# Expert tiles: rows transposed by VectorE in 32x32 blocks, first bias and Gelu in one ScalarE instruction

### Which function is being tuned?

```python
x = x + xattn0(layernorm(x), ctx, ctx)
x = x + ffn0(layernorm(x))          # the experts
x = x + xattn1(ctx, layernorm(x))
x = x + ffn1(layernorm(x))

def ffn0(flat):                     # flat: 4096 x 256
    logits = flat @ gate_w + gate_b
    topv, topi = lax.top_k(logits, 2)
    topw = softmax(topv)
    ...
    for e in range(8):              # w1: 256 x 1024, w2: 1024 x 256
        h = gelu(flat @ w1[e] + b1[e], approximate=False)
        acc += (h @ w2[e] + b2[e]) * routing[:, e]
```

### Which lines change?

The normed rows are written with their 256 columns permuted: column c*128+n goes to place 2n+c. From tile 2 on, the rows are loaded two tiles ahead instead of one, by four transfers for a tile, which put the 32-row blocks of a tile in place for a transpose by blocks; each piece of 64 floats (256 bytes) is a packet. VectorE transposes them in 32x32 blocks, two instructions for a tile, into a buffer in SBUF (turned), that takes the place of xT_ps. The first two tiles go through TensorE as before. VectorE's bias addition is gone: ScalarE reads h_ps and applies bias and Gelu in one instruction for each 128 of the 1024 features, as the bias is a value for each partition, so eight instructions for a tile in place of two.

```diff
+BLOCK = 32
+def interleaved(row):
+    return row.rearrange("p (n c) -> p c n", c=KC)
+def in_order_of(row):
+    return row.rearrange("p (c n) -> p c n", c=KC)
...
-    apply(lambda q: y_out[(b - 1) % 2][:, q, :], lambda q: norm2[(b - 1) % 2][:, q, :],
+    apply(lambda q: in_order_of(y_out[(b - 1) % 2][:, q, :]), lambda q: interleaved(norm2[(b - 1) % 2][:, q, :]),
           rstdb, mean_varb, rstd2_ready, norm2_ready, b - 1)
...
+        def in_parts(n, part):
+            rows = dram["slots_in"][bass.ds(n.t * SLOT_ROWS, SLOT_ROWS), part * KC * BLOCK:(part + 1) * KC * BLOCK]
+            return rows.rearrange("(i b) k -> b i k", b=BLOCK)
+        def of_part(n, part):
+            return x[n.u][part * BLOCK:(part + 1) * BLOCK].rearrange("b q (i k) -> b (q i) k", k=KC * BLOCK)
+        def transposed(n):
+            return xT_ps[:] if n.t0 < EARLY_TILES else turned
...
             # SyncE
-                n, o = b.shift(1), b.shift(-2)
+                n, o = b.shift(2), b.shift(-2)
...
-                    sp.dma_start(x[n.u][:], tiled(dram["slots_in"], n.t)).then_inc(x_loaded[n.u], 16)
+                    for part in range(PARTS):
+                        sp.dma_start(of_part(n, part), in_parts(n, part)).then_inc(x_loaded[n.u], 16)
...
             # TensorE
-                        wait(pe, pre_ready, (b.t - 1) * 2 + k + 1)
+                        wait(pe, gelu_done, (b.t - 1) * 2 + k + 1)
...
-                if has(n.t):
+                if has(n.t) and n.t0 < EARLY_TILES:
                     turn_x(n)
...
             # ScalarE
-                        act.wait_ge(pre_ready, b.t * 2 + k + 1)
-                        nc.scalar.activation(half(hidden, k), half(hidden, k), ACT.Gelu).then_inc(gelu_done, 1)
+                        act.wait_ge(h_filled, b.t * 2 + k + 1)
+                        wait(act, hT_ready, (b.t - 1) * 2 + k + 1)
+                        alone(act)
+                        for f in range(HF * k, HF * (k + 1)):
+                            bias = expert_w["b1T"][:, bass.ds(of_expert.of(b) * FC + f, 1)]
+                            last = nc.scalar.activation(hidden[:, f, :], h_ps[k][:, f % HF, :], ACT.Gelu, bias=bias)
+                        last.then_inc(gelu_done, 1)
...
             # VectorE
-            def add_b1(b, k):
...
+            def turn_x(n):
+                dve.wait_ge(x_loaded[n.u], loaded(n))
+                dve.wait_ge(xT_ready, n.t)
+                alone(dve)
+                for c in range(KC):
+                    last = nc.vector.transpose(turned[:, c, :].rearrange("p (i b) -> p i b", b=BLOCK),
+                                               x[n.u][:].rearrange("p q (i a c) -> p c (q i) a", c=KC, a=BLOCK)[:, c])
+                last.then_inc(xT_filled, 1)
...
                 if has(n.t) and n.t0 > 0:
                     places.read(n)
                     first_lo(n, 0)
+                if has(n.t) and n.t0 >= EARLY_TILES:
+                    turn_x(n)
...
-                    add_b1(b, 0)
                 if has(n.t) and n.t0 > 0:
                     first_lo(n, 1)
-                if has(b.t):
-                    add_b1(b, 1)
```

More of the change, by code:

```diff
@@ L568, in turn_norm2 @@
                         last = nc.tensor.transpose(spare[bank][:, c * SEQ + q * P:c * SEQ + (q + 1) * P],
-                                                   norm2[f % 2][:, q, c * P:(c + 1) * P], ident[:])
+                                                   interleaved(norm2[f % 2][:, q, :])[:, c], ident[:])
                 last.then_inc(filled[bank], 1)
@@ L802, in last_norm @@
                 for q in range(QT):
-                    nc.vector.tensor_scalar(norm2[f % 2][:, q, :], y_out[f % 2][:, q, :], mean_varb[:, q, 0:1], rstdb[:, q:q + 1],
+                    nc.vector.tensor_scalar(interleaved(norm2[f % 2][:, q, :]), in_order_of(y_out[f % 2][:, q, :]), mean_varb[:, q, 0:1], rstdb[:, q:q + 1],
                                             ALU.subtract, ALU.mult).then_inc(norm2_ready, 1)
@@ L2183, in experts @@
         HF = FC // 2
-        x = first_tile["x"]
+        x, turned = first_tile["x"], first_tile["turned"]
+        PARTS = P // BLOCK
         xT = [[w[:, u, :].rearrange("p (c n) -> p c n", c=KC) for u in range(2)] for w in kvT]
@@ L2196, in experts @@
         w1_hi, w1_ready = first_tile["w1_hi"], first_tile["w1_ready"]
-        h_filled, pre_ready = sem("h_filled"), sem("pre_ready")
+        h_filled = sem("h_filled")
         gelu_done, hT_hi, hT_ready = sem("gelu_done"), sem("hT_hi"), sem("hT_ready")
@@ L2211, in loaded @@
         def loaded(n):
-            return n.n * 16
+            return n.n * PARTS * 16
+        def in_parts(n, part):
[3 more added lines that the diff above has]
+            return x[n.u][part * BLOCK:(part + 1) * BLOCK].rearrange("b q (i k) -> b (q i) k", k=KC * BLOCK)
         class OfTiles:
@@ L2250, in body @@
                     alone(sp)
-                    sp.wait_ge(staged[n.u], loaded(n))
+                    sp.wait_ge(staged[n.u], n.n * 16)
                     alone(sp)
-                    sp.dma_start(x[n.u][:], tiled(dram["slots_in"], n.t)).then_inc(x_loaded[n.u], 16)
+                    for part in range(PARTS):
+                        sp.dma_start(of_part(n, part), in_parts(n, part)).then_inc(x_loaded[n.u], 16)
                 if has(o.t):
@@ L2348, in turn_x @@
             def turn_x(n):
[L2349 to L2352, removed]
+                pe.wait_ge(first_tile["gathered"][n.t0], ST * 16)
                 wait(pe, xT_ready, n.t)
@@ L2356, in turn_x @@
                     for q in range(ST):
-                        last = nc.tensor.transpose(xT_ps[:, c, q * P:(q + 1) * P], x[n.u][:, q, c * P:(c + 1) * P], const["ident"][:])
+                        last = nc.tensor.transpose(xT_ps[:, c, q * P:(q + 1) * P], interleaved(x[n.u][:, q, :])[:, c], const["ident"][:])
                 last.then_inc(xT_filled, 1)
@@ L2407, in _ @@
             routes.routed(act)
-            places = OfTiles(act, "place", PLACES)
+            routes.biases(act)
+            of_expert, places = OfTiles(act, "expert", EXPERTS), OfTiles(act, "place", PLACES)
             def half(ap, k):
@@ L2428, in body @@
                         nc.scalar.activation(w1[0][n.u][:, c, :], of_place(expert_w["w1"], c, place), ACT.Copy).then_inc(w1_hi, 1)
+                if has(b.t):
+                    of_expert.read(b)
+                if b.t0 == 0:
+                    for stored in kv_stored:
+                        act.wait_ge(stored, BATCHES // 4 * 32)
                 for k in range(2):
                     if has(b.t):
-                        act.wait_ge(pre_ready, b.t * 2 + k + 1)
-                        nc.scalar.activation(half(hidden, k), half(hidden, k), ACT.Gelu).then_inc(gelu_done, 1)
+                        act.wait_ge(h_filled, b.t * 2 + k + 1)
[5 more added lines that the diff above has]
+                        last.then_inc(gelu_done, 1)
                     if k == 0 and has(n.t):
                         act.wait_ge(xT_filled, n.t + 1)
-                        nc.scalar.activation(xT[0][n.u][:], xT_ps[:], ACT.Copy).then_inc(xT_hi, 1)
+                        nc.scalar.activation(xT[0][n.u][:], transposed(n), ACT.Copy).then_inc(xT_hi, 1)
                 if has(b.t):
@@ L2483, in body @@
                     of_expert.read(b)
-                    add_b1(b, 0)
                 if has(n.t) and n.t0 > 0:
                     first_lo(n, 1)
-                if has(b.t):
-                    add_b1(b, 1)
                 if has(n.t):
                     dve.wait_ge(xT_hi, n.t + 1)
-                    nc.vector.tensor_tensor(xT[1][n.u][:], xT_ps[:], xT[0][n.u][:].bitcast(F32), ALU.subtract).then_inc(xT_ready, 1)
+                    nc.vector.tensor_tensor(xT[1][n.u][:], transposed(n), xT[0][n.u][:].bitcast(F32), ALU.subtract).then_inc(xT_ready, 1)
                 if has(b.t):
@@ L2582, in build @@
                 "x": [mb(f"slot_x{n}", [P, ST, DIM]) for n in range(EARLY_TILES)], "w1": [mb(f"tile_w1_{s}0", [P, KC, HID], F32R) for s in ("hi", "lo")],
+                "turned": ctx_own[0][:],
                 "gathered": [sem(f"tile{n}_gathered") for n in range(EARLY_TILES)], "w1_hi": sem("tile_w1_hi"), "w1_ready": sem("tile_w1_ready"),
```

### Where does the old version spend its time?

How to read it: one execution, slowest core, us unless ns; L and a number is a source line. 1 busy time by engine, 2 the same in 40 slices (tenths; PEclk the granted TensorE clock), 3 DMA queues, 4 the chain that set the end, 5 groups by cost and what they waited for, 6 DMA issues and landing times. The chain is left out here.

```text
span 1218.4 us, 26789 instructions
## 1 busy us (share of the span) xinstructions
PE 1129.2 (93%) x9622; PEld 925.1 (76%) x9623; DVE 908.6 (75%) x1303; ACT 743.3 (61%) x983; POOL 611.8 (50%) x607
## 2 busy tenths in 40 slices
PE   3899999989899999999999999857999999999997
PEld 2566666679788999999999999745666666668886
DVE  7899999669488888878878777567888888743332
ACT  4687778856445555554555655365877887764442
POOL 3588777344686886722002000788877876002222
PEclk9999999989899999999999999956999999999999
DMA  6577766359936465523132111165656665402221
GB/s 216 202 254 249 268 237 227 132 201 355 325 127 195 142 190 167 174 100 113 43 112 69 34 52 43 55 229 185 216 196 217 208 229 183 155 28 70 69 69 35
DMA packets 121862, 194.19 MB, mean 159 GB/s; under 512 B 12208, under 2 KB 65456, under 8 KB 121648
## 3 DMA queue, kind: packets, MB, share of 16 engines
q1 hardware_dynamic: 105520, 148.57, 35.6%
q0 software_dynamic: 12656, 39.33, 10.3%
q10 hardware_dynamic: 3600, 5.12, 1.2%
HBM read 92.85 MB, written 51.12 MB: 118 GB/s over the span
## 5 line engine op out<-in xcount | busy, mean ns | idle before, releaser
L2389 PE MATMUL y_ps<-e_w,hiddenT_hi 128*128 x624 | 225.3, 403 | 1.9 <-DVE rows L2509 1.9
L2432 ACT ACTIVATE hidden<-hidden 128x1024 f32<-128x1024 f32 x78 | 82.8, 1062 | 190.6 <-DVE hidden L2470 168.1
L2372 PE MATMUL h_ps<-kvT_hi,tile_w_hi 128*128 128x256 f32 x624 | 179.2, 287 | 6.9 <-DVE kvT_lo L2492 6.9
L1673 DVE TENSOR_REDUCE neg_max<-big 128x4 fp32r<-128x1024 f32 x128 | 154.5, 1222 | 36.4 <-PE big L1397 33.8
L2372 PE MATMUL h_ps<-kvT_lo,tile_w_hi 128*128 128x256 f32 x624 | 178.5, 286 | 0.0
L2372 PE MATMUL h_ps<-kvT_hi,tile_w_lo 128*128 128x256 f32 x624 | 178.4, 286 | 0.0
L2390 PE MATMUL y_ps<-e_w,hiddenT_lo 128*128 x624 | 175.2, 281 | 0.0
L736 DVE TENSOR_REDUCE neg_max<-big 128x4 fp32r<-128x1024 f32 x128 | 155.1, 1217 | 23.3 <-PE big L485 22.0
L1567 ACT ACTIVATE probs<-big 128x1024 f32<-128x1024 f32 x128 | 130.7, 1023 | 46.2 <-PE big L1408 44.1
L644 ACT ACTIVATE probs<-big 128x1024 f32<-128x1024 f32 x128 | 130.6, 1022 | 44.3 <-PE big L496 44.2
L2498 DVE TENSOR_TENSOR hiddenT_lo<-hidden,hiddenT_hi 128x1024 fp32r<-128x1024 f32 x78 | 98.7, 1306 | 58.2 <-ACT hiddenT_hi L2443 53.7
(11 more groups left out here) (282 smaller groups left out, 2565.8 us busy)
## 6 DMA issues: line engine op xcount, KB each, us to landing
q_stack<-q_cut SPq DMA_DIRECT2D x96, 256.0 KB, 2.6
k_stack<-k_cut SPq DMA_DIRECT2D x72, 256.0 KB, 2.7
e_w<-in_L_ffn_w POOLq DMA_DIRECT2D x10, 1024.0 KB, 6.9
slots_out<-rows SPq DMA_DIRECT2D x39, 256.0 KB
slots_in<-rows POOLq DMA_DIRECT2D x37, 256.0 KB
slot_x<-slots_in SPq DMA_DIRECT2D x37, 256.0 KB
vals<-in_v_wide SPq DMA_DIRECT2D x16, 512.0 KB, 4.4
vals<-v_wide SPq DMA_DIRECT2D x16, 512.0 KB, 4.0
```

The costliest lines, as they stand in the source:

```text
L1673: nc.vector.tensor_reduce(neg_max[m % 2][:, :, :, g].rearrange("p q a -> p a q").bitcast(F32R), big[bank][:], AX.X, ALU.max, negate=True). ...
L2372: last = nc.tensor.matmul(h_ps[k][:, f % HF, :], w1[w][b.u][:, c, f * P:(f + 1) * P], xT[a][b.u][:, c, :], start=(n == 0), stop=(n == 3 * ...
L2389: nc.tensor.matmul(y_ps[q][:].rearrange("p s d -> p (s d)"), hT[0][o.u][:, f, rows], both, start=(f == 0), stop=False)
L2432: nc.scalar.activation(half(hidden, k), half(hidden, k), ACT.Gelu).then_inc(gelu_done, 1)
```

### What were the times without the change?

| | |
|---|---|
| median of 3 runs | 1220.1 us (1219.55 to 1221.68) |
| span of the profiled execution | 1218.4 us |
| TensorE (PE) busy over the span | 1129.2 us, 93% |
| VectorE (DVE) busy | 908.6 us, 75% |
| ScalarE (ACT) busy | 743.3 us, 61% |
| GpSimd (POOL) busy | 611.8 us, 50% |
| mean granted TensorE clock | 0.970 of full |
| DMA packets; under 512 B | 121862; 12208 |
| up matmuls of the expert tiles, first and last start | 315.3 and 776.0 us |

### Faster or slower?

Faster: a run takes 1.7% less time than it did.

| | before | changed |
|---|---|---|
| median, in the comparison of the two | 1219.84 us | 1200.12 us (1197.3 to 1202.22, 4 runs) |
| ratio | | 0.9831, 95% interval 0.9813 to 0.9849 |
| the profiled execution's own time, span | span 1218.4 us | 1199.93, span 1198.2 us |
| TensorE / VectorE / ScalarE busy | 1129.2 / 908.6 / 743.3 us | 1111.4 / 853.1 / 781.5 us |
| DMA packets; under 512 B | 121862; 12208 | 152055; 51872 |

The kernel is 19.7 us faster, 1.7%. Of the 20.2 us between the two spans, 17.5 have been gained when the last down matmul starts; the other 2.7 come behind it, in stages that run the same instructions. Of these, 1.8 arise at one wait of TensorE in the second attention, 0.79 us in this trace instead of 2.60; what ended it is not shown.

The account below looks back on a forecast made before the run. TensorE was taken to bound the expert stage. From 1220.1 us, 13.3 for the transposes' gap and about 1.7 for the stretch were subtracted and 1 for losses added, giving 1206 us, range 1201 to 1215.

Parts of the forecast that it names:

- only what TensorE loses counts: Expert stage: TensorE is busy 80.00 of 80.00 us, so only work taken from it shortens the stage.
- the price of the transposes: Between last up and first down matmul on TensorE: 0.36 us a tile for 37 of 39 tiles, 13.3 us in all.
- the first matmul behind them: First down matmul seems stretched to 0.48 us: at most 0.08 us a tile, 3 us; about 1.7 entered the sum.
- the rest of the change: First tiles with dense transfers, and earlier stage writing normed rows with a stride: a loss of 1 us.
- the move to ScalarE: Expert stage, off the path: ScalarE 2.9 us for 2.1, in all 7.6 us a tile of 11.85.
- The block transposes: VectorE, each tile: 0.6 us at the additions' speed, 2.4 at four times that; VectorE no busier, 9.5 of 11.85 us.
- the Gelus with bias: ScalarE, each tile: eight Gelus of 256 columns at an estimated 0.36 us each.
- The danger on the slow side: VectorE's strided block transposes over 2.5 us each: VectorE passes 12 us a tile, kernel 1238 us; chance of slower 0.09.

### Why was the prediction right in its direction and short in its size?

**The main cause.** The kernel got faster because TensorE, the only engine with no slack in the expert stage, lost the four transposes of 37 tiles: a tile takes 11.36 us instead of 11.85. Put back on TensorE alone, with nobody reading them, the transposes brought the kernel to 1217.77 us, 17.65 us above the changed one's 1200.12, of a gain of 19.7.

**Where TensorE sets the pace.** The prediction said that only what TensorE loses counts. In the steady tiles that holds. With bias and Gelu moved to ScalarE and nothing else changed, VectorE lost a fifth of its work in mid stage, and the tile stayed at 11.85 us. Over the whole kernel it does not quite hold: the time went from 1220.2 to 1217.0 us, 0.23%.

**The step that failed: two terms of the sum.** The prediction was 1206 us, range 1201 to 1215; measured are 1200.1, 0.9 us below the range. The way and the main cause were right. Two terms had the wrong size.

The first is the price of the transposes. They were put at 13.3 us, by the gap of 0.36 us that they leave between the last up and the first down matmul, and about 1.7 more for the first matmul behind them, which looked stretched by 0.08 us. Measured are 17.65 us, 0.48 a tile. In the traces the tile shows 0.49: the gap as read, the stretch at its full 0.08 (3.0 us in 37 tiles, not 1.7), and a further 0.05, because without transposes the down phase takes 5.65 and 5.56 us in turn and not 5.73. The last part was not looked for: the price was read from the gap and not from the whole period with and without the instruction. No row of the kernel before could give it, and why it arises is open. This term explains 2.7 of the 5.9 us by which 1206 was too high.

The second is the rest of the change. It was put at a loss of 1 us, for denser transfers in the first tiles and rows written with a stride, and the move to ScalarE at nothing. Measured, all that is not transposes brought 2.1 us (19.7 less 17.65), which explains 3.1 more. The move of bias and Gelu to ScalarE brought 3.2 us by itself, and the changed kernel with its transposes put back is 2.4 us faster than the kernel before; both intervals exclude zero. One place can be named: between the third and the fourth down phase of the kernel before, TensorE waits 1.93 us for a low part from VectorE, and with bias and Gelu on ScalarE that wait is gone. The rest of this term stays open.

Losses did appear in the first tiles of the changed kernel's trace. Its first down phase starts 5.0 us earlier than before, and its third at the same time as before (359.47 and 359.45 us). The interval between its first and second is 18.0 us instead of 12.6; TensorE waits 3.9 us in it for VectorE, one of whose passes was held up beside GpSimd. Behind the last down matmul 2.7 us were gained, mostly at one wait whose end is not explained. The four executions of the changed kernel lay 4.9 us apart and the 27 of the kernel before 6.6, so single traces do not tell pieces of this size from chance.

**VectorE and ScalarE.** Both sizes of the prediction hold. The block transposes took 0.76 us a tile, near the lower bound of 0.6; the Gelus with bias 0.39 us each against an estimate of 0.36. VectorE is less busy than before: 56.6 us in 80 of mid stage instead of 64.1.

**What the prediction did not see.** It treated the move of bias and Gelu to ScalarE as off the path, with nothing to bring. By itself the move brings 3 us, but it is what makes the other half pay. With the bias addition left on VectorE, the same relief of TensorE gave 1223.5 us, slower than before by 0.24% [0.02, 0.47]. VectorE then takes 11.1 us for a tile of 11.36, and each of GpSimd's seven passes of about 5.4 us over the expert weights holds up VectorE passes with two SBUF inputs, for instance 3.95 us instead of 0.68. With GpSimd's pass cut to 1.6 us, that same kernel took 1203.6 us. With the changed kernel's VectorE loaded by 2.2 us a tile of unread passes, it took 1216.9 us. The danger on the slow side was named as transposes over 2.5 us each; the one that the runs show was VectorE's slack against GpSimd, and the change had already paid for it. That it had was luck, as the prediction did not weigh it.

### What carries over to other kernels?

When the busiest engine is relieved, ask at once which engine is next and how much slack it keeps for its longest hold-up, not for its average: 2.4 us a tile moved off VectorE were worth 3 us while TensorE was slow and 23 once TensorE was fast (1223.5 against 1200.1). Two halves of a change can be worth +3 and -3 us alone and 20 together, so neither is judged alone. To price an instruction on an engine that is always busy, put it there with nobody reading it, and compare whole periods.

### What did the runs show of the hardware?

- A VectorE pass with both inputs in SBUF was held up to the end of a GpSimd pass of 5.4 us over SBUF: 3.95 us for a pass of 0.68, 4.96 for one of 1.2. A pass that reads PSUM beside SBUF ran at 1.21 us in the same stretch. This shows in the kernel before, too: a pass of 1.2 us took 4.49, and the tile around it 12.02 us instead of 11.85. In the changed kernel, GpSimd and VectorE:

```profile
562.41 5.48 POOL L2301 TENSOR_TENSOR e_w<-e_w 128x2048 fp32r<-128x2048 f32 x1
```

```profile
564.01 4.96 DVE L2491 TENSOR_TENSOR tile_w_lo<-e_w,tile_w_hi 128x1024 fp32r<-128x1024 f32 x1
```

The VectorE pass ends at 568.97, 1.08 us behind GpSimd's end at 567.89, about what a pass of this size takes. By moving the input of kvT_lo from PSUM to SBUF, the change added a pass that can be held up in this way. No run with VectorE's transposes has this input in PSUM.
- In the kernel with the bias addition left on VectorE, a wait of 2.88 us of TensorE cost as much again: the granted clock was 0.50 (1.2 GHz) in the 4 us behind it, and the up phase took 8.49 us instead of 5.76.
- Four transposes between two phases of matmuls cost 0.49 us a tile and eight 0.81. The 32 matmuls behind them took 5.73 and 5.63 us, and 5.65 and 5.56 in turn with none; no run tells why.
